# Layer normalisations applied on GpSimd instead of VectorE, in a fused cross-attention and mixture-of-experts kernel

### Which function is being tuned?

```python
def _layernorm(x, axis=-1, eps=1e-05):
    m = jnp.mean(x, axis=axis, keepdims=True)
    v = jnp.var(x, axis=axis, keepdims=True)
    return (x - m) / jnp.sqrt(v + eps)

def _L0_xattn_ref(q, k, v, mask, wq, bq, wk, bk, wv, bv, wo, bo):   # H = 16 heads of 32
    qh = _split_heads(q @ wq.T + bq, B)
    kh = _split_heads(k @ wk.T + bk, B)
    vh = _split_heads(v @ wv.T + bv, B)
    scores = jnp.einsum('bhqd,bhkd->bhqk', qh, kh) / math.sqrt(D_K)
    scores = jnp.where(mask == 0, jnp.float32(-1000000000.0), scores)
    attn = jax.nn.softmax(scores, axis=-1)
    out = jnp.einsum('bhqk,bhkd->bhqd', attn, vh)
    ...
    return out @ wo.T + bo
...
x = x + _L0_xattn_ref(_layernorm(x), ctx_1024, ctx_1024, mask, wq, bq, wk, bk, wv, bv, wo, bo)
x = x + _L0_ffn_ref(_layernorm(x), Wg, W1, W2, W3)     # 8 experts, each takes its top n/8 tokens
```

### Which lines change?

Both normalisations are applied on GpSimd, a tile at a time, between the additions of `add_up`. The statistics of the next input are taken two tiles in unit 0 and two in unit 1, those of the sum in units 2 to 4, apart from the reading of the projection. The mask rows are written after the first or second maximum instead of ahead of the first. The semaphore of the stored sum is split, so that the second normalisation of a tile waits for half of the store.

```diff
@@ -316,7 +317,7 @@
-                sp.dma_start(rows(out, b, t), tok2[:, t, :]).then_inc(x2_out, 16)
+                sp.dma_start(rows(out, b, t), tok2[:, t, :]).then_inc(x2_out[t // 2], 16)
...
@@ -755,13 +757,6 @@
                     dve.wait_ge(xres_b, KT * (b - 1) + t + 1)
                     nc.vector.tensor_tensor(out=tok2[:, t, :], in0=bank[:, :], in1=tok2[:, t, :], op=ALU.add).then_inc(x2_done, 1)
-                    dve.wait_ge(x2_done, KT * (b - 1) + t + 1)
-                    nc.vector.bn_stats(out=stats[:, 1, t, :], in_=tok2[:, t, :]).then_inc(bn2, 1)
-                    if t == KT - 1:
-                        dve.wait_ge(bn2, KT * b)
-                        dve.sem_inc(stats_seen, 1)
-                        for i in range(KT):
-                            nc.vector.bn_aggr(out=mv[:, 1, i, :], in_=stats[:, 1, i, :]).then_inc(mv2, 1)
                 elif kind == "rs":
                     dve.wait_ge(job_done, done)
@@ -773,6 +768,16 @@
                                             in1=xT_hi[:, :, s].bitcast(F32), op=ALU.subtract).then_inc(xT_lo_done, 1)
 
+            def statistics2(b, t):
+                dve.wait_ge(x2_done, KT * (b - 1) + t + 1)
+                nc.vector.bn_stats(out=stats[:, 1, t, :], in_=tok2[:, t, :]).then_inc(bn2, 1)
+
+            def moments2(b):
+                dve.wait_ge(bn2, KT * b)
+                dve.sem_inc(stats_seen, 1)
+                for t in range(KT):
+                    nc.vector.bn_aggr(out=mv[:, 1, t, :], in_=stats[:, 1, t, :]).then_inc(mv2, 1)
+
             def keep_from_mask(b):
                 dve.wait_ge(keep_in, 16 * (b + 1))
@@ -801,27 +806,22 @@
                 nc.vector.tensor_tensor(out=at_f[:, u % 2, :], in0=ps_av[u % 2][:, 0, :], in1=at_f[:, u % 2, :], op=ALU.mult).then_inc(at_f_done, 1)
 
-            def statistics(b):
+            def statistics(b, tiles):
                 dve.wait_ge(x_in, 16 * (b + 1))
-                for t in range(KT):
+                for t in tiles:
                     nc.vector.bn_stats(out=stats[:, 0, t, :], in_=tok[:, t, :]).then_inc(bn1, 1)
-                dve.wait_ge(bn1, KT * b + KT)
+
+            def moments(b):
+                dve.wait_ge(bn1, KT * (b + 1))
                 dve.sem_inc(stats_seen, 1)
                 for t in range(KT):
                     nc.vector.bn_aggr(out=mv[:, 0, t, :], in_=stats[:, 0, t, :]).then_inc(mv1, 1)
 
-            def apply_norm(tokens, which, done, tiles=range(KT)):
-                for t in tiles:
-                    nc.vector.tensor_scalar(out=tokens[:, t, :], in0=tokens[:, t, :], scalar1=mv[:, which, t, 0:1], scalar2=rstd[:, which, t:t + 1],
-                                            op0=ALU.subtract, op1=ALU.mult).then_inc(done, 1)
-
             nc.vector.memset(qs[ROWS_MASK:P, :, :, :].bitcast(F32), 1.0).then_inc(stack_init, 1)
             dve.wait_ge(consts_in, 5 * 16)
             dve.wait_ge(pool_init, POOL_INIT)
-            statistics(0)
-            dve.wait_ge(rstd1, 2)
-            apply_norm(tok, 0, xn1)
-
+            statistics(0, range(KT))
+            moments(0)
             dve.wait_ge(stack_init, 2)
             keep_from_mask(0)
@@ -850,21 +850,32 @@
                             read(b, kind, t, ps_job[BANK[place]], job_base(b) + n + 1)
 
-                    if u == 0:
-                        mask_row(b, 1)
-                    if u == 6 and not last:
-                        mask_row(b + 1, 0)
                     if has_next:
                         maximum(unit + 1, 0)
...
                         kind, t, n = table[u - 1]["b"]
                         read(b, kind, t, ps_job[1], job_base(b) + n + 1)
+                    if u == 6 and not last:
+                        mask_row(b + 1, 0)
+                    if u == 1 and not last:
+                        statistics(b + 1, (2,))
                     if has_next:
                         maximum(unit + 1, 1)
                     fill("as", "lt", "rs")
+                    if u == 0:
+                        mask_row(b, 1)
+                    if u == 1 and not last:
+                        statistics(b + 1, (3,))
+                    if u in (3, 4) and not first:
+                        statistics2(b, 2 * u - 5)
                     if has_next:
                         maximum(unit + 1, 2)
+                    if u == 1 and not last:
+                        moments(b + 1)
+                    if u == 4 and not first:
+                        moments2(b)
+                    if has_next:
                         maximum(unit + 1, 3)
                     fill("a", "k", "o")
@@ -872,18 +883,12 @@
                         normalise(unit - 1, (u - 1) % UNITS)
                     fill("bs", "lt", "rs")
+                    if u in (2, 3) and not first:
+                        statistics2(b, 2 * u - 4)
                     if u == 0 and not last:
-                        statistics(b + 1)
-                    if u == 1 and not last:
-                        dve.wait_ge(rstd1, 2 * (b + 2))
-                        apply_norm(tok, 0, xn1)
+                        statistics(b + 1, (0, 1))
                     if u == 3 and not last:
                         keep_from_mask(b + 1)
-                    if u in (4, 5) and not first:
-                        if u == 4:
-                            dve.wait_ge(x2_out, 16 * KT * b)
-                            dve.wait_ge(rstd2, 2 * b)
-                        apply_norm(tok2, 1, xn2, (2 * u - 8, 2 * u - 7))
 
             over_batches(dve, B, body)
@@ -891,10 +896,10 @@
                 if kind != "rt":
                     read(B, kind, t, ps_job[n % 2], JOBS_END + n + 1)
-                if (kind, t) == ("o", KT - 1):
-                    dve.wait_ge(x2_out, 16 * KT * B)
-                    dve.wait_ge(rstd2, 2 * B)
-                    apply_norm(tok2, 1, xn2)
+                if kind == "o":
+                    statistics2(B, t)
+                    if t == KT - 1:
+                        moments2(B)
 
         @block.gpsimd
@@ -903,6 +908,20 @@
                 pool.wait_ge(done, made + 1)
                 nc.gpsimd.tensor_tensor(out=rstd[:, which, :], in0=rstd[:, which, :], in1=half[:, :], op=ALU.pow).then_inc(done, 1)
+
+            def normed(b, t):
+                pool.wait_ge(rstd1, 2 * (b + 1))
+                pool.sem_inc(sigma_seen, 1)
+                nc.gpsimd.tensor_scalar(out=tok[:, t, :], in0=tok[:, t, :], scalar1=mv[:, 0, t, 0:1], scalar2=rstd[:, 0, t:t + 1],
+                                        op0=ALU.subtract, op1=ALU.mult).then_inc(xn1, 1)
+
+            def normed2(b, t):
+                pool.wait_ge(rstd2, 2 * b)
+
+                pool.wait_ge(x2_out[t // 2], 32 * b)
+                pool.sem_inc(sigma_seen, 1)
+                nc.gpsimd.tensor_scalar(out=tok2[:, t, :], in0=tok2[:, t, :], scalar1=mv[:, 1, t, 0:1], scalar2=rstd[:, 1, t:t + 1],
+                                        op0=ALU.subtract, op1=ALU.mult).then_inc(xn2, 1)
 
             def ctx_rest(b, t):
@@ -948,6 +967,8 @@
             ctx_rest(0, 1)
             inverse_sigma(0, mv1, KT, rstd1, 0)
+            for t in range(KT):
+                normed(0, t)
             ctx_rest(0, 2)
             ctx_rest(0, 3)
@@ -971,13 +992,26 @@
                     if u == 1 and not last:
                         inverse_sigma(0, mv1, KT * (b + 2), rstd1, 2 * (b + 1))
+                    if u in (2, 3) and not last:
+                        normed(b + 1, u - 1)
+                        if u == 3:
+                            normed(b + 1, 3)
+                    if u == 5 and not first:
+                        normed2(b, 2)
+                        normed2(b, 3)
                     if u == 4 and not first:
                         inverse_sigma(1, mv2, KT * b, rstd2, 2 * (b - 1))
+                    if u == 4 and not first:
+                        normed2(b, 0)
                     add_up(unit, 0)
+                    if u == 4 and not first:
+                        normed2(b, 1)
                     if u in (1, 2) and not last:
                         ctx_rest(b + 1, 2 * u - 2)
                         ctx_rest(b + 1, 2 * u - 1)
                     add_up(unit, 1)
+                    if u == 1 and not last:
+                        normed(b + 1, 0)
                     if u == UNITS - 1:
                         residual_bias(b, 0)
@@ -988,6 +1022,8 @@
                 residual_bias(B - 1, t)
             inverse_sigma(1, mv2, KT * B, rstd2, 2 * (B - 1))
+            for t in range(KT):
+                normed2(B, t)
 
 
```

More of the change, by code:

```diff
@@ L159, in attention @@
         x2_done = sem("x2_done")
-        x2_out = sem("x2_out")
+        x2_out = [sem(f"x2_out{i}") for i in range(2)]
         bn2, mv2 = sem("bn2"), sem("mv2")
@@ L163, in attention @@
         stats_seen = sem("stats_seen")
+        sigma_seen = sem("sigma_seen")
         xn2 = sem("xn2")
@@ L414, in _ @@
                 store_router(B - 1, t)
-            sp.wait_ge(x2_out, 16 * KT * B)
```

(2 more changed lines are left out.)

### Where does the old version spend its time?

How to read it: one execution, slowest core, us unless ns; L and a number is a source line. 1 busy time by engine, 2 the same in 40 slices (tenths; PEclk the granted TensorE clock), 3 DMA queues, 4 the chain that set the end, 5 groups by cost and what they waited for, 6 DMA issues and landing times. The chain is left out here.

```text
span 3358.8 us, 51511 instructions
## 1 busy us (share of the span) xinstructions
PE 2932.6 (87%) x17729; PEld 2235.6 (67%) x17729; DVE 2080.2 (62%) x2422; ACT 1172.3 (35%) x2039; POOL 1493.7 (44%) x914
## 2 busy tenths in 40 slices
PE   6888888888888888888888897239999999999998
PEld 4566666666666666666666664128888888878887
DVE  4777777867877877777767774663534435344331
ACT  2444444444444444444444443101321222213221
POOL 2666666665666666666656665301111111121111
PEclk8899999999999999999989997559999999999999
DMA  5345445345354354354354441211322313333221
GB/s 172 96 124 146 115 125 146 107 133 146 88 153 138 94 155 136 96 152 138 94 145 125 116 127 54 104 50 26 101 66 69 97 45 99 81 69 91 55 58 22
DMA packets 147264, 348.75 MB, mean 104 GB/s; under 512 B 16240, under 2 KB 17520, under 8 KB 140976
## 3 DMA queue, kind: packets, MB, share of 16 engines
q1 hardware_dynamic: 132784, 312.98, 31.3%
q0 software_dynamic: 14336, 33.56, 5.5%
HBM read 227.33 MB, written 117.70 MB: 103 GB/s over the span
## 5 line engine op out<-in xcount | busy, mean ns | idle before, releaser
L789 DVE TENSOR_REDUCE mx<-ps_max 128x2 f32<-128x1024 f32 x512 | 626.2, 1223 | 392.0 <-PE ps_max L487 391.1
L661 ACT ACTIVATE probs<-ps_exp 128x512 f32<-128x512 f32 x1024 | 610.6, 598 | 696.2 <-PE ps_exp L498 688.6
L931 POOL TENSOR_TENSOR psumk<-probs 128x1024 f32<-128x1024 f32 x128 | 303.5, 2371 | 728.2 <-PE ps_av L526 698.1
L931 POOL TENSOR_TENSOR psumk<-psumk,probs 128x1024 f32<-128x1024 f32 x256 | 614.3, 2400 | 28.0 <-ACT probs L661 11.5
L487 PE MATMUL ps_max<-ks,qs 98*128 98x512 f32 x1024 | 367.8, 443 | 225.4 <-DVE mx L789 203.2
L1610 POOL DMA_INDIRECT out<-y,idx_out x64 | 102.8, 1606 | 921.6 <-DVE y L1506 694.6
L498 PEld LDWEIGHTS ps_exp<-qs,ks 100*128 100x128 f32 x2048 | 392.5, 201 | 119.2 <-issue 38.5
L498 PE MATMUL ps_exp<-qs,ks 100*128 100x256 f32 x2048 | 450.7, 305 | 3.2 <-ACT probs L661 2.5
L1364 PE MATMUL ps_h<-exT_hi,ew_hi 128*128 128x512 f32 x1024 | 402.2, 393 | 1.5 <-DVE exT_lo L1482 1.5
L1364 PE MATMUL ps_h<-exT_lo,ew_hi 128*128 128x512 f32 x1024 | 399.6, 390 | 0.0
L1364 PE MATMUL ps_h<-exT_hi,ew_lo 128*128 128x512 f32 x1024 | 399.1, 390 | 0.0
(11 more groups left out here) (199 smaller groups left out, 5084.6 us busy)
## 6 DMA issues: line engine op xcount, KB each, us to landing
qs<-q_parts SPq DMA_DIRECT2D x192, 256.0 KB, 4.2
ks<-k_parts SPq DMA_DIRECT2D x192, 256.0 KB, 6.5
w_stage<-in_weights SPq DMA_DIRECT2D x48, 1024.0 KB, 4.8
tok<-in_x SPq DMA_DIRECT2D x32, 1024.0 KB, 6.2
k_parts<-k_st SPq DMA_DIRECT2D x64, 512.0 KB, 4.4
q_parts<-q_st SPq DMA_DIRECT2D x64, 512.0 KB, 4.3
ctx_f<-in_ctx SPq DMA_DIRECT2D x64, 256.0 KB, 7.5
out<-tok SPq DMA_DIRECT2D x64, 256.0 KB, 3.8
```

The costliest lines, as they stand in the source:

```text
L661: nc.scalar.activation(probs[:, kt, h, :], ps_exp[:, h, :], ACT.Exp, scale=SCALE).then_inc(exp_done, 1)
L789: nc.vector.tensor_reduce(out=mx[:, :, pair], in_=ps_max[:, :, :], axis=AX_X, op=ALU.max).then_inc(max_done, 1)
L931: nc.gpsimd.tensor_tensor(out=psumk[:, :, :], in0=probs[:, 0] if step == 0 else psumk[:, :, :], in1=probs[:, step + 1], op=ALU.add).then_i ...
```

### What were the times without the change?

| | before |
|---|---|
| time, median of 3 runs | 3367.81 us (3357.19 to 3374.04) |
| profiled execution, its own time / span | 3360.58 us / 3358.8 us |
| mean granted TensorE clock | 0.94 |
| busy share: PE, DVE, ACT, POOL | 87%, 62%, 35%, 44% |
| DVE L815, applications of both normalisations | 128 times, 201.3 us, 537 ns at least, 1516 ns median |
| POOL L931, additions of the exponentials | 384 times, 917.8 us |

### Faster or slower?

The kernel now needs 3.1% less time.

The changed kernel took 3257.02 us (median of 4 runs, 3255.62 to 3264.76) against 3362.78 us for the kernel before beside it: a ratio of 0.9686 (0.9653 to 0.9719), 106 us less. It was forecast at 3225 us.

The account below looks back on a forecast made before the run. TensorE was taken to set the pace, held up by VectorE, whose maxima queue behind the normalisations' applications. The sum was 3368 - 156 (shorter long units) + 13 (late additions and ends) = 3225 us, 8 times in 10 between 3170 and 3310 us.

Parts of the forecast that it names:

- TensorE held up by maxima behind the applications: Before the score matmuls of L487, TensorE idles 225.4 us, 203.2 us of it released by a maximum on VectorE.
- Both long units come down to 14.4 us: The units of 19.80 and 19.40 us fall to 14.4 us, saving 10.4 us a batch, 156 us over 15.
- The displaced statistics and mask rows: On VectorE, mask conversions stay and short waits remain behind the displaced statistics; no gain entered in the sum.
- 1.29 us for an application on GpSimd: Price from a 128x512 subtraction on GpSimd; eight tiles take 10.3 us a batch, against 45.3 us idle.
- two in one hole of 5.07 us: Two tiles' applications still fit GpSimd's 5.07 us idle before its first addition of a unit.
- 13 us for late additions and the two ends: Late additions delaying exponentials, plus four applications at either end of the attention at GpSimd's pace: 13 us together, estimated.
- The rival of 4 us an application: GpSimd applications cost some 4 us, overrunning units 3 and 5; about 3390 us; chance of slower by over 0.5%: 0.07.

### Why the prediction came near, and where its steps failed

**The main cause.** The kernel became 106 us faster (3362.8 to 3257.0 us, ratio 0.9686) for the largest part because the four applications of the first normalisation no longer stand on VectorE ahead of the score maxima of unit 2: the stretch of a batch from VectorE's reciprocal in unit 1 to that in unit 2, which held them, went from 19.1 to 12.6 us, 6.5 us in each of 14 middle batches or 91 us in the profiled execution. With only these put back on VectorE that stretch was 18.8 us again, and the kernel took 3310.9 us, a ratio of 0.9818 (0.9791 to 0.9844). The time came back by less than 91 us because other stretches, above all those that end in units 4, 6 and 7, were then 0.3 to 1.1 us shorter than in the changed kernel. Spreading the statistics and moving the mask rows, alone, gave 1.26% or 42 us (ratio 0.9874, 0.9845 to 0.9903). The first normalisation moved on top of that brought the ratio to 0.9652 (0.9607 to 0.9697). So of the 3.1 percentage points of the ratio the first move is worth 2.2 where the second has not been made and 1.3 where it has. The second move is worth 0.6 points without the first (0.9874 to 0.9818) and nothing that can be measured beside the first (0.9652 to 0.9686).

**TensorE held up by maxima behind the applications: right.** Idle time of TensorE before the score matmuls for the maxima, released by a maximum, went from 203.2 to 64.4 us.

**Both long units come down to 14.4 us, 5.4 + 5.0 = 10.4 us a batch: this step failed, for one of the two.** It took the wait that the profile showed in unit 6, behind two applications of the second normalisation, for the only one. The read of the key projection there also waits until the key before has been spilled to memory, and the spill lay behind 1.5 MB of loads, a 1 MB store and the spill of q. In one batch before the change VectorE came to that read 0.27 us ahead of the spill's landing; with the applications gone it came 6.5 us ahead and TensorE stood 4.4 us; the stretch of unit 6 went only from 20.1 to 19.2 us. Moving that 1 MB store behind the spills brought the stretch to 15.9 us and the changed kernel to 3206.4 us (ratio 0.9490, 0.9454 to 0.9527); in the kernel before the same edit was worth nothing (ratio 0.9992, 0.9965 to 1.0019). Where the forecast had 5.4 + 5.0 = 10.4 us a batch, the two stretches gave 0.84 + 6.52 = 7.36 us. Forecast were 156 us over 15 batches; measured were 113.7 us between the first and the last reciprocal, with the displaced statistics and mask rows among them.

**The displaced statistics and mask rows: left out of the sum.** The forecast gave them no gain and only short waits. Alone they shortened a batch by 3.1 us, among it 1.1 us where the statistics of the next input had stood in one block. In the changed kernel the 1.1 us are still there, but the stretches that end in units 4 and 7 are longer than before (15.6 and 15.1 against 15.2 and 14.5 us) and no longer shorter. That unit 2 gave 6.5 us instead of 5.0, and the displaced work something that was not forecast, made up for part of what unit 6 withheld; that 3225 us came as near as it did was in this part luck.

**1.29 us for an application on GpSimd, and two in one hole of 5.07 us: too low, and the hole was that of another unit.** The price was that of a subtraction of the same tile; the application with two scalars a partition took 2.1 us. Two of them, 4.14 us, roughly fill the 5.07 us of the unit in which that hole was read, but in unit 3 GpSimd had been idle for only 2.79 us, and there its first addition started 3.5 us behind the reciprocal. ScalarE's exponentials waited 48.8 us in all for additions on GpSimd (0.2 us before), all of it in the stretches that end in units 3 and 4. With only the first normalisation on GpSimd these waits were 47.0 us; with only the second the trace shows none. The rival of 4 us an application, by which the kernel would have become slower, did not come about.

**13 us for late additions and the two ends: too low.** The stretches that end in units 3 and 4, where the exponentials waited, were 13.4 and 15.6 us against 13.1 and 14.5 with the first normalisation on VectorE, 1.4 us a batch or 19 us over 14 batches. The start cost 4.1 us, ahead of the first reciprocal. At the end four applications in a row took 8.26 us on GpSimd and 1.92 us on VectorE, and TensorE waited 2.65 us longer for them (6.82 against 4.17 us); the rest of the 6.7 us behind the last reciprocal is not shown to be theirs. Together that is about 26 us, an estimate from these rows.

The Trainium skill, in "GPSIMD Engine Reference", section 3.1, says that "use DVE for elementwise" (DVE is VectorE) stays the rule for as long as GpSimd's software has not caught up. For four tiles in a row this case agrees, 8.26 us on GpSimd against 1.92 on VectorE with GpSimd idle; the kernel gained all the same, since VectorE stood in the way of TensorE and GpSimd had time.

### What carries over to other kernels?

When a stall that is to be removed has a named releaser, look for what else the same stretch waits for and how far ahead it was: a wait of 0.27 us in front of a late instruction is a wait of 6.5 us as soon as that instruction comes early. Such a pair is told apart by trying the second remedy with and without the first: here, moving the store that the spill lay behind was worth nothing in the kernel before (ratio 0.9992), and with the change it took the ratio from 0.9686 to 0.9490. A slower engine with idle time may well take work from a faster one on the path, but its idle time has to be read in the unit where the work is put (2.79 us here, where 5.07 had been read in another), and it does not pay where nothing runs beside it, as at the two ends.

### What did the runs show of the hardware?

The applications on VectorE took 1.62 us in the mean of all 128 before and 0.54 at the least; the four at the end of the attention, where GpSimd stood still, took 0.54 us each and 1.92 us together. On GpSimd they took 2.1 us in either place. The Trainium skill, in "SBUF — State Buffer", section "Who interferes with whom", says that a VectorE instruction in a 2-port mode and a GpSimd instruction exclude each other from a shared port pair for their whole length; the long times on VectorE agree with that, but no run here shows which mode the applications ran in, or the port by itself.

After the 4.44 us in which TensorE stood still, the granted clock of the next stretch was 0.84 of full speed, a mean over its two levels, 1.2 and 2.4 GHz, and the stretch took 15.28 us; after a wait of 0.79 us, with the store moved, it was 1.00 and took 13.76. In this pair the longer stall thus cost about 1.5 us beyond its own length; over the fourteen middle batches the stretch took 15.06 and 13.76 us, 1.3 us apart.
